# Sorting stage of a graph network: ELU from an exponential and a rectified line, and the second bias added on VectorE in the ranking part

**Trace summary.** The page is one execution under the profiler, slowest core; times in us unless marked ns, Lnnn a source line. Parts: engine busy times, 40 slices in busy tenths (PEclk is TensorE's granted clock), DMA queues, the critical chain, the costliest instruction groups (busy, mean ns, idle before and its releaser), DMA issues. The chain is left out here.

```text
span 4611.6 us, 59418 instructions
## 1 busy us (share of the span) xinstructions
PE 3564.8 (77%) x14977; PEld 2225.9 (48%) x14977; DVE 3399.2 (74%) x10483; ACT 2207.6 (48%) x4450; POOL 3093.2 (67%) x2777
## 2 busy tenths in 40 slices
PE   5677777745777566659997999999699768687975
PEld 3465556533444456524443555555344357564321
DVE  7778878864666588835553888888789779797964
ACT  1366666631333377722334777777333313123742
POOL 1378878755777488766662888888667666462557
PEclk9888989877999788869998999999899979898988
DMA  3344444432333377634442344343334268684863
GB/s 93 96 125 117 127 117 126 124 87 69 96 96 96 85 209 203 199 105 132 140 131 71 131 131 131 128 135 129 107 114 135 96 192 254 155 194 141 274 193 113
DMA packets 463646, 621.80 MB, mean 135 GB/s; under 512 B 71541, under 2 KB 220204, under 8 KB 463308
## 3 DMA queue, kind: packets, MB, share of 16 engines
q1 hardware_dynamic: 402700, 534.09, 37.6%
q0 software_dynamic: 54912, 83.37, 8.4%
q10 hardware_dynamic: 5696, 0.55, 0.1%
HBM read 402.95 MB, written 218.46 MB: 135 GB/s over the span
## 5 line engine op out<-in xcount | busy, mean ns | idle before, releaser
L1180 PE MATMUL ps<-big,Whh 128*128 128x512 f32 x1176 | 537.5, 593 | 0.5 <-ACT big L1385 0.5
L697 PE MATMUL ps<-W2b,hid 128*128 128x128 f32 x1568 | 252.1, 328 | 196.2 <-DVE rN L882 148.8
L1600 PE MATMUL ps<-big,We 128*128 128x512 f32 x800 | 362.1, 606 | 4.7 <-DVE agg L1776 2.2
L697 PEld LDWEIGHTS ps<-W2b,hid 128*128 128x128 f32 x1568 | 239.1, 239 | 233.2 <-issue 231.4
L1180 PEld LDWEIGHTS ps<-big,Whh 128*128 128x128 f32 x1176 | 212.7, 191 | 214.1 <-issue 211.2
L1213 POOL TENSOR_TENSOR big<-big 128x512 f32<-128x512 f32 x196 | 248.0, 1286 | 84.1 <-ACT big L1207 84.1
L712 ACT ACTIVATE hid<-ps,b 128x512 f32<-128x512 f32 x196 | 133.8, 687 | 299.7 <-PE ps L690 271.0
L594 POOL DMA_INDIRECT me<-node_tab,ix x208 | 216.6, 1041 | 72.3 <-issue 54.3
L1750 DVE SCALAR_TENSOR_TENSOR big<-r2N,zN 128x512 f32<-128x512 f32 x400 | 256.0, 692 | 9.0 <-issue 6.9
L601 POOL DMA_INDIRECT meta<-me,rank_ix x208 | 214.9, 1033 | 63.1 <-issue 63.1
L1600 PEld LDWEIGHTS ps<-big,We 128*128 128x128 f32 x800 | 153.7, 195 | 196.6 <-issue 196.6
(11 more groups left out here) (403 smaller groups left out, 10929.3 us busy)
## 6 DMA issues: line engine op xcount, KB each, us to landing
xN<-x_tab SPq DMA_DIRECT2D x196, 256.0 KB, 3.2
h_tab<-yN SPq DMA_DIRECT2D x124, 256.0 KB
krow<-key_row SPq DMA_DIRECT2D x100, 256.5 KB
agg<-in_xt SPq DMA_DIRECT2D x98, 256.0 KB
big<-x_tab SPq DMA_DIRECT2D x98, 256.0 KB
x_tab<-hid SPq DMA_DIRECT2D x98, 256.0 KB
agg<-x_tab SPq DMA_DIRECT2D x98, 256.0 KB
x_tab<-zN SPq DMA_DIRECT2D x98, 256.0 KB, 2.0
```

The costliest lines, as they stand in the source:

```text
L697: last = nc.tensor.matmul(OUT0[:, spans[j]], hid1[g % 2][:, c, spans[j]], W2b[:, c, :], start=(c == 0), stop=(c == 1))
L1180: last = nc.tensor.matmul(bank[:, :], Whh[:, l, c * D:(c + 1) * D], h, start=True, stop=not both)
L1600: last = nc.tensor.matmul(MS[:, :], We[:, l * NTYPE + t, :], masked[g % 2][:, t, :], start=(t == 0), stop=(t == NTYPE - 1))
```

**Starting point.**

- Time, median of 3 runs: 4622.97 us (4620.81 to 4624.23)
- Profiled execution, its own time: 4613.64 us
- Its span: 4611.6 us
- Span of the exponentials of the sorting stage: first starts at 46.0 us, last at 973.8 us
- 100 to 150 us (histogram part): PE, DVE, ACT, POOL busy: 38.75, 49.66, 14.26, 11.91 us of 50
- 500 to 550 us (ranking part): PE, DVE, ACT, POOL busy: 40.91, 41.06, 35.15, 39.80 us of 50
- 300 to 900 us (ranking part): ACT busy, its groups added: 405 us of 600

**Computes.**

```python
def _layernorm(x, axis=-1, eps=1e-05):
    m = jnp.mean(x, axis=axis, keepdims=True)
    v = jnp.var(x, axis=axis, keepdims=True)
    return (x - m) / jnp.sqrt(v + eps)
...
    # in _L0_gnn_ref; agg is the mean of the messages that arrive at a node, zero where none does
    z = jnp.concatenate([x, agg], axis=1)
    return jax.nn.elu(z @ W2a + b2a) @ W2b + b2b
...
    x = _layernorm(x + _L0_gnn_ref(x, edge_index, edge_attr_128, ...), axis=-1)
```

**Modification.** ELU becomes min(exp(x), 1) + max(x, 0), which is ELU plus one. ScalarE makes both terms from the projection (exponential, then rectified line, into two buffers, three deep), and VectorE joins them in one instruction of 1024 elements. The one too much is taken back from the second bias: `b2b_less` is b2b minus the column sums of W2b, made once in the setup by two matmuls and four subtractions. The projection's PSUM buffers (now two, one for each half) come free after ScalarE, and the output has two PSUM buffers in place of one. GpSimd adds the bias to x for the first twelve groups only; from then on VectorE adds x to the output, and the bias to that sum in a second instruction. The stages of a group lie one dense step later, there is one step more, and x is loaded one step later.

```diff
                 dve.wait_ge(wf_p, 1)
                 nc.vector.tensor_tensor(b0[:, 6:8], b0[:, 4:6], B[0][:, 0:2], ADD).then_inc(floats, 1)
+                for j in range(J):
+                    last = nc.vector.tensor_tensor(b2b_less[:, j, :], b2b_bc[:, j, :], H[1][0][:, 0:D], SUB)
+                last.then_inc(floats, 1)
                 dve.wait_ge(tpe, 3)
                 nc.vector.tensor_copy(me[:, :, 0:3].rearrange("p t f -> p f t"), ef[:, 0:3, :]).then_inc(floats, 1)
                 nc.vector.tensor_copy(ix[:, IX_SRC, :], ef[:, 0, :]).then_inc(floats, 1)
                 nc.vector.tensor_copy(ix[:, IX_DST, :], ef[:, 1, :]).then_inc(floats, 1)
                 nc.vector.memset(inv_e[:, :], 1.0).then_inc(floats, 1)
-                dve.wait_ge(floats, 6)
+                dve.wait_ge(floats, 7)
 
             @block.tensor
             def _(pe):
...
                                 last = nc.tensor.matmul(B[0][:, c:c + 1], W2a[:, 1 + q, c * P:(c + 1) * P], b0[:, 2 + q:3 + q],
                                                         start=(q == 0), stop=(q == 1))
+                        for c in range(2):
+                            last = nc.tensor.matmul(H[1][0][:, 0:D], ones[:, :], W2b[:, c, :], start=(c == 0), stop=(c == 1))
                         last.then_inc(wf_p, 1)
...
         ph = Phase()
         (hoth, histd, cum, tot, off, offs, start_, tabs, own_d, has_d, map_d, hot, hotT, looked, counted, based, eqd, radd, base_w, ranked,
-         hidd, expd, tmin, elud, xbd, y1d, r1d, st1d, mvd, epsd, powd, shd, x1d) = ph.sems(33)
-        tab_st, mv_set, squared, squared_hi, hot_hi = ph.sems(5)
+         hidd, reld, elud, xbd, y1d, r1d, st1d, mvd, epsd, powd, shd, x1d) = ph.sems(32)
+        tab_st, mv_set, squared, squared_hi, hot_hi, added = ph.sems(6)
         rows_in, x_in, xt_in, o1 = ph.sems(2), ph.sems(3), ph.sems(4), ph.sems(3)
         noted, stored = gat_a, sca_a
...
         COUNT, LOOK = PS[0:2], PS[2:4]
 
 
-        HB, OUT0 = [PS[4], PS[5], PS[7]], PS[6]
+        HB, OUT0 = PS[4:6], PS[6:8]
         xd = [*x2N[0], spare_x]
         xt = [agg[u][:, h, :] for u in range(2) for h in range(2)]
-        hid1 = hid2[0]
+        hid1, above = [*hid2[0], hid3[0]], [*hid2[1], hid3[1]]
         r1, x1, st1 = rN, [*yN, x2N[1][0]], norm_bufs[0][0]
         bias = [b0[:, 4 + h:5 + h] for h in range(2)]
         spans = [slice(j * P, (j + 1) * P) for j in range(J)]
-        LAST = NG + 5
+        LAST = NG + 6
 
         def moment(q):
             return mvq[q][:, 0:2 * J].rearrange("p (j m) -> p j m", j=J)
@@ -518,6 +525,7 @@
                 taken += 1
         plan += [("table", 0), ("dense", taken), ("dense", taken + 1)]
         taken += 2
+        POOL_BIAS = taken - 3
         slots, left, begun = J * (EG + 2), LAST - taken, taken
         for n in range(slots):
...
                         sp.dma_start(key_bc[k][:, :], raw_rows[2 + k, i * GR:(i + 1) * GR].partition_broadcast(P)).then_inc(rows_in[k], 16)
 
                 def load_x(g):
-                    after(sp, xbd, g - 3)
+                    if g - 3 < POOL_BIAS:
+                        after(sp, xbd, g - 3)
+                    else:
+                        after(sp, added, g - 3 - POOL_BIAS)
                     if g == NG - 1:
                         sp.dma_start(flat(xd[g % 3])[0:TAILP, :], tail(a["x"])).then_inc(x_in[g % 3], 16)
                     else:
@@ -570,11 +581,10 @@
                     sp.dma_start(group(x1_tab, g), flat(x1[g % 3])).then_inc(o1[g % 3], 16)
 
                 def dense(k):
-                    staged(k + 1, NG, load_x)
+                    staged(k, NG, load_x)
                     staged(k + 2, NG, load_xt)
-                    staged(k - 5, NG, store1)
-
-                load_x(0)
+                    staged(k - 6, NG, store1)
+
                 load_xt(0)
                 load_xt(1)
...
                 def add_bias(g):
                     after_ring(pool, x_in, g, 16)
                     after(pool, r1d, g - 2)
-                    nc.gpsimd.tensor_tensor(flat(xb[g % 2]), flat(xd[g % 3]), flat(b2b_bc), ADD).then_inc(xbd, 1)
+                    nc.gpsimd.tensor_tensor(flat(xb[g % 2]), flat(xd[g % 3]), flat(b2b_less), ADD).then_inc(xbd, 1)
 
                 def power(g):
                     after(pool, epsd, g)
@@ -627,8 +637,8 @@
                     nc.gpsimd.tensor_tensor(rsq[g % 2][:, 0:J], veq[g % 2][:, 0:J], mhalf[:, 0:J], ALU.pow).then_inc(powd, 1)
 
                 def dense(k):
-                    staged(k - 1, NG, add_bias)
-                    staged(k - 3, NG, power)
+                    staged(k - 3, POOL_BIAS, add_bias)
+                    staged(k - 4, NG, power)
 
...
                 def hidden(g):
                     after_ring(pe, xt_in, g, 16)
                     for h in range(2):
-                        after(pe, elud, 2 * g + h - 3)
-                        nc.tensor.matmul(HB[(2 * g + h) % 3][:, :], W2a[:, 0, h * P:(h + 1) * P], xt[g % 4], start=True, stop=True).then_inc(hidd, 1)
+                        after(pe, reld, 2 * g + h - 2)
+                        nc.tensor.matmul(HB[h][:, :], W2a[:, 0, h * P:(h + 1) * P], xt[g % 4], start=True, stop=True).then_inc(hidd, 1)
 
                 def out0(g):
-                    after(pe, elud, 2 * g + 1)
-                    after(pe, r1d, g - 1)
+                    after(pe, elud, g)
+                    after(pe, r1d, g - 2)
                     for j in range(J):
                         for c in range(2):
-                            last = nc.tensor.matmul(OUT0[:, spans[j]], hid1[g % 2][:, c, spans[j]], W2b[:, c, :], start=(c == 0), stop=(c == 1))
+                            last = nc.tensor.matmul(OUT0[g % 2][:, spans[j]], hid1[g % 3][:, c, spans[j]], W2b[:, c, :], start=(c == 0), stop=(c == 1))
                     last.then_inc(y1d, 1)
 
                 def dense(k):
-                    staged(k - 2, NG, out0)
+                    staged(k - 3, NG, out0)
                     staged(k, NG, hidden)
...
             @block.scalar
             def _(act):
                 def exps(g):
-                    after(act, y1d, g - 2)
+                    after(act, y1d, g - 3)
+                    after(act, elud, g - 3)
                     for h in range(2):
                         after(act, hidd, 2 * g + h)
-                        last = nc.scalar.activation(hid1[g % 2][:, h, :], HB[(2 * g + h) % 3][:, :], ACT.Exp, bias=bias[h])
-                    last.then_inc(expd, 1)
+                        nc.scalar.activation(hid1[g % 3][:, h, :], HB[h][:, :], ACT.Exp, bias=bias[h])
+                        nc.scalar.activation(above[g % 3][:, h, :], HB[h][:, :], ACT.Relu, bias=bias[h]).then_inc(reld, 1)
 
...
                     last.then_inc(x1d, 1)
 
                 def dense(k):
-                    staged(k - 4, NG, scale1)
+                    staged(k - 5, NG, scale1)
                     staged(k, NG, exps)
 
...
 
                 def residual1(g):
                     after(dve, y1d, g)
-                    after(dve, xbd, g)
                     after(dve, x1d, g - 2)
-                    nc.vector.tensor_tensor(flat(r1[g % 2]), OUT0[:, :], flat(xb[g % 2]), ADD).then_inc(r1d, 1)
+                    if g < POOL_BIAS:
+                        after(dve, xbd, g)
+                        nc.vector.tensor_tensor(flat(r1[g % 2]), OUT0[g % 2][:, :], flat(xb[g % 2]), ADD).then_inc(r1d, 1)
+                    else:
+                        after_ring(dve, x_in, g, 16)
+                        nc.vector.tensor_tensor(flat(r1[g % 2]), OUT0[g % 2][:, :], flat(xd[g % 3]), ADD).then_inc(added, 1)
+
+                def bias1(g):
+                    if g >= POOL_BIAS:
+                        after(dve, added, g - POOL_BIAS)
+                        nc.vector.tensor_tensor(flat(r1[g % 2]), flat(r1[g % 2]), flat(b2b_less), ADD).then_inc(r1d, 1)
 
...
                     after(dve, powd, g - 2)
                     nc.vector.tensor_scalar(veq[g % 2][:, 0:J], moment(g % 2)[:, :, 1], EPS, None, ADD).then_inc(epsd, 1)
 
-                def elu_low(g):
-                    after(dve, expd, g)
-                    nc.vector.tensor_scalar(hid1[g % 2][:, :, :], hid1[g % 2][:, :, :], 1.0, -1.0, MIN, ADD).then_inc(tmin, 1)
-
-                def elu_high(g):
-                    after(dve, tmin, g)
-                    for h in range(2):
-                        nc.vector.scalar_tensor_tensor(hid1[g % 2][:, h, :], HB[(2 * g + h) % 3][:, :], bias[h], hid1[g % 2][:, h, :], ADD, MAX).then_inc(elud, 1)
+                def elu(g):
+                    after(dve, reld, 2 * g + 1)
+                    nc.vector.scalar_tensor_tensor(hid1[g % 3][:, :, :], hid1[g % 3][:, :, :], 1.0, above[g % 3][:, :, :], MIN, ADD).then_inc(elud, 1)
 
                 def dense(k):
-                    staged(k - 4, NG, shift)
-                    staged(k - 1, NG, elu_low)
-                    staged(k - 3, NG, residual1)
```

(13 more changed lines are left out.)

**Predicted.** GpSimd was taken to pace the ranking part, with ScalarE and VectorE close behind after the change. Savings of 64 us there and 9 us in the histogram, less 1 us setup, were summed as 73 us: 4550 us, range 4505 to 4600.

**Outcome.** The kernel now needs 2.2% less time.

| | before | after |
|---|---|---|
| Median | 4619.05 us (10 runs) | 4521.38 us (9 runs, 4500.64 to 4539.62) |
| Ratio to before | 1 | 0.9782, 95% interval 0.9759 to 0.9806 |
| Profiled execution, span | 4611.6 us | 4504.7 us |
| Histogram ends (first scan starts) | 164.8 us | 165.5 us |
| Stage ends (first instruction of VectorE in the next) | 1003.5 us | 896.5 us |

The kernel became 2.2% faster, 98 us by the medians. The profiled executions differ by 106.9 us, and the ranking part alone by 107.7 us: all of the gain lies there.

A forecast was written before the change was run, and what follows sets the result against it.

The forecast's parts named there:

- GpSimd sets the pace: Ranking part: GpSimd paces at 9.5 us per group; removing bias additions and waits before them takes 1.4 us per group.
- fewer waits cross engines: Projections come free after ScalarE instead of VectorE, and the output has two PSUM buffers; no size was given.
- ScalarE and VectorE then stand at about the same figure: Ranking part: GpSimd would allow 8.1 us per group, but both stand near that; half of 1.4 us saved, 64 us.
- a second limit at 7.8 us of 8.1 us: Ranking part: two rectified lines add 1.37 us per group to ScalarE, making 7.8 us against GpSimd's 8.1 us.
- VectorE stays about where it was: VectorE gains a bias addition of about 0.68 us, loses the 0.72 us clamp; minimum-and-add does the two halves' volume.
- The histogram part saves 9 us: Histogram part: VectorE is 99% busy, and 13 groups save the clamp's 0.72 us, some 9 us.
- The setup costs a microsecond more: Setup: a microsecond is added to the time.

**Why the prediction was right in direction and range, and where it was off.**

The main cause. In the ranking part GpSimd was occupied nearly all the time, and the change takes 84 additions of 1.28 us from it there, 107.5 us; the ranking part became 107.7 us shorter (838.7 to 731.0 us) and the kernel 98 us faster (ratio 0.9782, 0.9759 to 0.9806). With the additions put back on GpSimd, and all else as changed, the kernel took 4593 us (ratio 0.9947), so three quarters of the gain went. A second power of 1.01 us per group on GpSimd lengthened the ranking part by 81.8 us, near the 90.7 us that these powers take: GpSimd's occupied time still paces the changed kernel. That the two figures of 107 us agree so closely is partly chance: GpSimd's transfers took 32 us more than before, and its waits for VectorE about 20 us less.

But the relief works only together with the other half of the change. In the old kernel with the bias moved to VectorE alone, nothing was gained (4632 us, ratio 1.0023, 0.9997 to 1.0048): GpSimd then waited 110.8 us of 550 for VectorE. In the kernel before, VectorE had waited only 7.2 us of 550 for GpSimd's power and GpSimd 21.9 us for VectorE, so neither was clearly ahead of the other. The loop from VectorE's residual over the single output buffer, TensorE's output, its projection, the exponential and back to VectorE's ELU held nearly the same pace as GpSimd. The change opens that loop in several places. The second output buffer is worth 42.9 us of the ranking part (with one buffer the kernel took 4548 us). VectorE's shorter ELU is worth part of the rest: an added clamp, 0.6 us more of VectorE per group, lengthened the ranking part by 25.9 us with one output buffer and 29.0 us with two. How the remainder divides between ScalarE's early release of the projections and the later steps was not tried.

Point by point:

- GpSimd sets the pace, 9.5 us per group, and the change takes 1.4 us from it. Right in kind: the sum of its transfers, their issue, powers and additions filled the 600 us that were read. Incomplete: with the bias moved alone GpSimd's time fell and the kernel's did not. That the loop was opened too stood in the prediction as a remark ("fewer waits cross engines"), without a price, and it was a condition of the whole gain. That GpSimd's transfers would take 32 us more, mainly those that begin beside the new ELU, was not foreseen.
- ScalarE and VectorE then stand at about the same figure, so only half of the 1.4 us comes through, 64 us. This is the term that was mis-sized: 107.7 us came through in the ranking part, 1.25 us for each of the 86 groups whose bias moved. ScalarE, forecast as a second limit at 7.8 us of 8.1 us, holds nothing there: without the rectified line, 1.35 us less per group, the ranking part was as long (730.1 for 731.0 us) and the kernel took 4503 us, with an interval that meets the other. VectorE does stand close, as 0.6 us more on it cost a third to a half of itself, but at the load that the change gives it, it waits for GpSimd 52.3 us of 550.
- VectorE stays about where it was. Its load per group fell: from 300 to 850 us it was busy 448.69 us before, which is 7.8 us for each group of 9.5 us, and 474.48 us after, which is 6.9 us for each group of 8.0 us. The one instruction of 1024 elements took 1.213 us, where two halves and the clamp had taken 0.74, 0.74 and 0.72 us, and VectorE's comparisons in the ranking part are no longer lengthened by GpSimd's additions (338 to 292 ns).
- The histogram part saves 9 us, VectorE being 99% busy there. Wrong in its result: the part ended at 165.5 us for 164.8 us. A saving was there, but the addition of GpSimd now began behind its power, beside VectorE's one-hot comparisons, and each of the ten additions there held one of them, 1.39 us for 0.28 us. With the bias of all groups on VectorE the part ended at 157.7 us.
- The setup costs a microsecond more. The first exponential started at 47.0 us instead of 46.0 us, as forecast.

In sum 73 us off were forecast, 4550 us (the terms as stated, 64 and 9 us off and 1 us on, make 72 us, and half of 1.4 us is 0.70 us, not the 0.75 us that was used), and 98 us came: more in the ranking part than forecast, less the 9 us that the histogram part did not give. The profiled execution of the changed kernel, 4506 us, lies at the fast end of its runs (4500.64 to 4539.62 us), so the 107.7 us of the trace stand beside 98 us of the medians.

**What to carry to other kernels.**

Where an engine is occupied all the time and a loop through the other engines runs at nearly its pace, relieving one alone gains little: here nothing for GpSimd alone, and a quarter of the whole for the rest of the change alone. Look for both in the waits. A change that does both can gain the full time that it takes from the fuller engine; then ask which engine is next by who waits for whom, not by the busy share (ScalarE at 89% here was not in the way). Count the issue time ahead of GpSimd's indirect transfers as occupied (0.30 us each here). Price what new instructions of VectorE do to GpSimd's transfers beside them. When work of GpSimd moves to another place in the order, look at what VectorE does in that moment.

**What the runs showed of the hardware that was not expected.**

One addition of 512 elements on GpSimd (1.32 us) that starts with a VectorE comparison of 256 bf16 elements held the comparison for 1.39 us instead of 0.28 us, while such an addition beside VectorE's statistics lengthened nothing (four of them took 0.86 us with it and without it, in the ranking part of the kernel before), and a GpSimd power of 4 elements, 1.13 us long, lengthened none of the comparisons beside it. In the ranking part the longest instruction of the comparison with mask (two inputs in SBUF) was 2.32 us before and 0.80 us after the change; with the additions back on GpSimd it was 2.33 us.

The other way round, GpSimd's indirect transfers were longer beside an instruction of VectorE: all 72 that began while VectorE's ELU of 1024 elements (two inputs in SBUF) ran took over 1.2 us, 1.53 us in the mean and up to 2.34 us, where the 285 that began beside none of VectorE's instructions with two large inputs in SBUF (this ELU, the bias addition, the comparison with mask) took 1.00 us. In the ranking part the 416 transfers took 32 us more than before.

The Trainium skill, GPSIMD Engine Reference, section Key points, says that GpSimd shares its SBUF interfaces with VectorE and contends with VectorE instructions in a 2-port performance mode or with two SBUF inputs. The trace agrees: the comparison with two SBUF inputs fell from 2.32 to 0.80 us at its longest when the additions left.
